# Routing the payload lists with VectorE's second inputs in PSUM and four columns side by side

## The edit

The ranks' four PSUM banks are idle while a list is routed. The payload values `vals` and the two tables of places (`near_r`, `near_c`) are copied there as pairs of 2-byte numbers read as one 4-byte number, and each of the five VectorE operations of a half then has one input in SBUF and one in PSUM. For the tables to fit, they and all the operands hold 4 columns side by side where they held 8. The offsets of the values change so that no half of a pair is zero, with the same sum in the end.

```diff
@@ -236,7 +236,7 @@
         nc, i = self.nc, self.i
         ctx, sb, ps, sem = self.scope()
         with ctx:
-            T8, HT = 8, 32
+            T8, HT = 4, 32
             key, oth = sb("key", [P, 3, FT], I32), sb("oth", [P, FT], I32)
             hi = sb("hi", [P, FT], BF16)
             mask = [sb(f"mask{n}", [P, FT], BF16) for n in range(4)]
@@ -255,7 +255,7 @@
             ended, gsum = sb("ended", [P, GC, NB]), sb("gsum", [P, GC])
             places_r, places_c = sb("iotar", [P, P, T8], BF16), sb("iotac", [P, SLOTS, T8], BF16)
             chunk = sb("chunk", [P, MC])
-            rb, cb, vals = sb("rb", [P, FT], BF16), sb("cb", [P, FT], BF16), sb("vals", [P, 3, FT], BF16)
+            rb, cb = sb("rb", [P, FT], BF16), sb("cb", [P, FT], BF16)
             stage = sb("stage", [P, SETS[2], 3, SLOTS])
             dsum = sb("dsum", [P, SETS[2], MC])
             below = sb("below", [P, 5, MC, NB + 1])
@@ -273,6 +273,10 @@
             Q = spare[:, 2 * RN + 2 * VN:2 * RN + 2 * VN + VN // 3].rearrange("p (a c b) -> p a c b", a=HT // T8, b=T8)
 
             rank = [ps(f"rank{n}", [P, FT]) for n in range(2)]
+            held = [x[:, :].bitcast(BF16) for x in rank]
+            vals = [held[0][:, 0:FT], held[0][:, FT:2 * FT], held[1][:, 0:FT]]
+            near_r = held[1][:, FT:FT + P * T8].rearrange("p (r b) -> p r b", b=T8)
+            near_c = held[1][:, FT + P * T8:FT + (P + SLOTS) * T8].rearrange("p (c b) -> p c b", b=T8)
             ptot = ps("ptot", [P, 512])
             small = ps("small", [P, 512])
             routed = [ps(f"routed{n}", [P, 512]) for n in range(2)]
@@ -628,6 +632,8 @@
                     src = key[:, 0, 0:w] if g == 1 else oth[:, :]
                     m2, m3, f = mi[:, 0:w], mj[:, 0:w], posf[:, 0:w]
 
+                    c(v.tensor_copy(near_r.bitcast(F32), places_r[:, :, :].bitcast(F32)))
+                    c(v.tensor_copy(near_c.bitcast(F32), places_c[:, :, :].bitcast(F32)))
                     c(v.tensor_copy(m2, f))
                     c(v.tensor_scalar(m3, m2, 2, P - 1, ALU.logical_shift_right, ALU.bitwise_and))
                     c(v.tensor_copy(rb[:, 0:w], m3))
@@ -637,11 +643,14 @@
 
                     c(v.tensor_scalar(m2, src, N - 1, None, ALU.min))
                     c(v.tensor_scalar(m3, m2, P - 1, None, ALU.bitwise_and))
-                    c(v.tensor_scalar(vals[:, 1, 0:w], m3, float(-P), None, ALU.add))
+                    c(v.tensor_scalar(mask[1][:, 0:w], m3, float(P), None, ALU.add))
                     c(v.tensor_scalar(m3, m2, 7, None, ALU.logical_shift_right))
-                    c(v.tensor_scalar(vals[:, 0, 0:w], m3, float(-(NB - 1)), None, ALU.add))
+                    c(v.tensor_scalar(mask[0][:, 0:w], m3, float(-(NB + 1)), None, ALU.add))
                     c(v.tensor_scalar(m3, kk, P - 1, None, ALU.bitwise_and))
-                    c(v.tensor_scalar(vals[:, 2, 0:w], m3, float(-P), None, ALU.add))
+                    c(v.tensor_scalar(mask[2][:, 0:w], m3, float(-P), None, ALU.add))
+
+                    for q in range(3):
+                        c(v.tensor_copy(vals[q][:, 0:w].bitcast(F32), mask[q][:, 0:w].bitcast(F32)))
 
                     def keep(s):
 
@@ -659,12 +668,12 @@
                             return x[:, h * HT:(h + 1) * HT].rearrange("p (a b) -> p a b", b=T8).unsqueeze(2)\
                                 .to_broadcast([P, HT // T8, wide, T8])
 
-                        v.tensor_tensor(R[n % 2][:, :, :, :], places_r[:, :, :].unsqueeze(1).to_broadcast([P, HT // T8, P, T8]),
+                        v.tensor_tensor(R[n % 2][:, :, :, :], near_r.unsqueeze(1).to_broadcast([P, HT // T8, P, T8]),
                                         over(rb, P), ALU.is_equal)
-                        c(v.tensor_tensor(Q[:, :, :, :], places_c[:, :, :].unsqueeze(1).to_broadcast([P, HT // T8, SLOTS, T8]),
+                        c(v.tensor_tensor(Q[:, :, :, :], near_c.unsqueeze(1).to_broadcast([P, HT // T8, SLOTS, T8]),
                                           over(cb, SLOTS), ALU.is_equal))
                         for q in range(3):
-                            ins = v.tensor_tensor(V[n % 2][:, q, :, :, :], Q[:, :, :, :], over(vals[:, q, :], SLOTS), ALU.mult)
+                            ins = v.tensor_tensor(V[n % 2][:, q, :, :, :], Q[:, :, :, :], over(vals[q], SLOTS), ALU.mult)
                         c(ins)
                         dve.sem_inc(s_rv, 1)
                         halves[0] += 1
```

## What the kernel has to compute

```python
edge_index = jnp.stack([src, dst])                        # 106250 edges
x = x + _L0_gnn_ref(_layernorm(x), edge_index, edge_attr_32, ...)   # sums by src: list 0
...
x = x + _L1_gnn_ref(_layernorm(x), ..., src, dst)         # attention by dst: list 1
x = x + _L1_ffn_ref(_layernorm(x)[None], ..., L1_ffn_edge_index)[0] # 131072 edges, by dst: list 2

# in each graph part, for example
ex = jnp.exp(e - emax[dst])
denom = jax.ops.segment_sum(ex, dst, num_segments=n)
out = jax.ops.segment_sum(hp[src] * alpha[:, None], dst, num_segments=n)
```

## Baseline

| what | before |
|---|---|
| time, median of 3 runs | 7529.46 us |
| the profiled execution: its time, its span | 7504.89 us, 7503.1 us |
| routing of list 1 (26 halves): first `R` to last copy of the result | 311.6 to 624.6 us |
| routing of list 2 (32 halves): the same | 840.8 to 1224.0 us |
| matmuls of the routing (L463) | 1856, median 547 ns each, one starting every 0.37 us |
| VectorE's `R` (L662), `Q` (L664), each `V` (L667), medians | 2291, 1284, 1301 ns |
| GpSimd's indirect DMAs of the attributes (L340) | 832, median 972 ns, busy 983.2 us, first at 82.7 us, last at 1318.1 us |
| granted clock of TensorE in the routing, share of full speed | 0.50 |

### One profiled run, no edit

The page is one execution under the profiler, slowest core; times in us unless marked ns, Lnnn a source line. Parts: engine busy times, 40 slices in busy tenths (PEclk is TensorE's granted clock), DMA queues, the critical chain, the costliest instruction groups (busy, mean ns, idle before and its releaser), DMA issues. The chain is left out here.

```text
span 7503.1 us, 121197 instructions
## 1 busy us (share of the span) xinstructions
PE 5403.8 (72%) x27581; PEld 3244.1 (43%) x27581; DVE 5507.1 (73%) x19032; ACT 3618.6 (48%) x11575; POOL 4472.6 (60%) x4467
## 2 busy tenths in 40 slices
PE   6697695896599995666666566666646777777777
PEld 4333232793255563444444444444422444444435
DVE  8867765895322226777777777777768999999987
ACT  0000000342122222777777377777736888888862
POOL 4788788775150001777777177777716777777740
PEclk8656555897699997999999799999977999999979
DMA  6111112220100002444445244444422111111114
GB/s 146 25 21 23 24 21 52 49 55 9 31 4 0 0 0 64 108 108 108 109 108 106 66 108 106 108 107 108 106 28 44 28 28 28 28 28 27 28 28 127
DMA packets 558836, 431.49 MB, mean 58 GB/s; under 512 B 348740, under 2 KB 491572, under 8 KB 558132
## 3 DMA queue, kind: packets, MB, share of 16 engines
q0 software_dynamic: 172192, 285.97, 17.2%
q1 hardware_dynamic: 348308, 120.28, 6.9%
q10 hardware_dynamic: 37632, 17.48, 1.0%
HBM read 345.08 MB, written 79.02 MB: 57 GB/s over the span
## 5 line engine op out<-in xcount | busy, mean ns | idle before, releaser
L1081 POOL DMA_INDIRECT G<-tab_gat,pay x1880 | 1807.5, 961 | 1484.1 <-DMA pay<-pay_sorted 912.0
L1081 POOL DMA_INDIRECT G<-tab_rt,pay x1236 | 1172.4, 949 | 598.5 <-issue 301.2
L340 POOL DMA_INDIRECT attr_sorted<-rows,pos x832 | 983.2, 1182 | 328.1 <-issue 252.8
L1101 PE MATMUL pA<-identb,G 128*20 128x128 bf16 (+1 forms) x3116 | 395.2, 226 | 947.4 <-DMA G<-tab_gat,pay 824.5
L1155 PE MATMUL pU<-G,PM 128*128 128x257 f32 x3760 | 1008.3, 392 | 2.5 <-DVE acc L1468 2.4
L1101 PEld LDWEIGHTS pA<-identb,G 128*20 128x20 bf16 (+1 forms) x3116 | 167.1, 92 | 1475.4 <-DMA G<-tab_gat,pay 1210.2
L1200 ACT ACTIVATE aT<-pA 20x256 bf16<-20x256 bf16 (+1 forms) x1249 | 526.2, 421 | 560.4 <-PE pA L1101 553.3
L463 PE MATMUL routed<-X 128*128 128x204 bf16 x1856 | 681.4, 548 | 117.1 <-DVEq L669 117.1
L741 POOL DMA_INDIRECT pay_sorted<-pay,pos x493 | 503.3, 1021 | 367.5 <-POOLq L133 190.5
L1371 DVE TENSOR_REDUCE mt<-pW 128x4 f32<-128x2048 f32 x309 | 705.6, 2284 | 12.5 <-PE pW L1119 12.2
L1155 PEld LDWEIGHTS pU<-G,PM 128*128 128x128 f32 x3760 | 663.8, 197 | 59.1 <-ACT PM L1252 2.4
(11 more groups left out here) (393 smaller groups left out, 12482.0 us busy)
## 6 DMA issues: line engine op xcount, KB each, us to landing
G<-tab_gat,pay POOLq DMA_INDIRECT x1880
G<-tab_rt,pay POOLq DMA_INDIRECT x1236, 2.4
expert_parts<-pos SPq DMA_DIRECT2D x144, 128.0 KB, 1.7
yl<-expert_parts SPq DMA_DIRECT2D x36, 512.0 KB, 4.0
attr_sorted<-zattr SPq DMA_DIRECT2D x1, 16896.0 KB, 55.7
rows<-attr_sorted ACTq DMA_DIRECT2D x256, 66.0 KB
attr_sorted<-rows,pos POOLq DMA_INDIRECT x832, 2.2
rows<-in_edge_attr_dram SPq DMA_DIRECT2D x51, 256.0 KB, 3.9
```

What stands on the lines that cost most here:

```text
L340: pool.indirect_dma_start(out=self.attr_sorted, out_offset=bass.IndirectOffsetOnAxis(ap=pos0[:, t:t + 1], axis=0), in_=rows[:, j, k, :], i ...
L1081: pool.indirect_dma_start(out=G[:, j, k, 0:R], out_offset=None, in_=table, in_offset=bass.IndirectOffsetOnAxis(ap=pay[:, g % (2 * PART), k ...
L1101: ins = nc.tensor.transpose(pA[j % len(pA)][:, k * P:(k + 1) * P], parts[:, k, 0:ROWS], self.identb[:, :])
```

## Measured

Faster: a run takes 1.7% less time than it did.

The changed kernel takes 7397.97 us (median of 4 runs, 7393.55 to 7402.64) against 7526.07 us for the kernel before (7520.33 to 7534.14): a ratio of 0.9829, 95% interval 0.9812 to 0.9846, 128 us by the medians. The profiled execution's span is 7396.4 us where it was 7503.1 us, 107 us less.

The account below looks back on a forecast made before the run. GpSimd's DMA chain was taken to set the sorting block's end, at 1319 us, falling to near 1210 us if VectorE also ended by then. Sum: 7529 - 107 = 7422 us, range 7400 to 7500 us.

Parts of the forecast that it names:

- main mechanism: In routing: with one VectorE input in PSUM, holds of GpSimd's DMAs, about 115 us, go; GpSimd finishes near 1210 us.
- VectorE at half its rate: Routing: PSUM input means one element per cycle, 14 us a half, routings 120 us longer, 7610 us; slower 0.14.
- TensorE's speed-up: Routing matmuls: elements 8 bytes apart, not 16, are read faster, at 9 us a half or less, from 12.
- the gain of that case: Sorting block: if TensorE doesn't speed up, VectorE's end near 1280 us caps the gain at 40 us.
- VectorE's end: Sorting block: faster matmuls bring it 150 us forward; it must come by about 1210 us as well.
- the sum: Whole kernel: 107 us taken off 7529 us, giving 7422 us.

## Looking back

### Why the prediction was wrong, though its main mechanism held

I forecast 7422 us, at the least 7400 us, and faster with a chance of 0.80. It came to 7398 us: the right way, but 24 us below the forecast and 2 us below the range.

**The main cause is as forecast: VectorE no longer holds up GpSimd.** An indirect DMA is held when GpSimd is busy with it beyond its usual 0.97 us, until about 0.84 us after the end of a VectorE operation. Routing goes by 58 halves, each of 32 columns of edges; in each VectorE builds the operand `R` with one operation and the operand V with three. GpSimd's 832 indirect DMAs set the end of the sorting block, and their busy time fell from 983.2 to 871.7 us, the block's last DMA came 112 us earlier, and the traced span is 107 us shorter. I had put the holds in the routing at 115 us and the block's end near 1210 us; counted one by one the holds were 114 us before and nothing after, and the block ended at 1207 us. That it is the two inputs in SBUF, and not the shorter routing, is shown by the kernel with four columns side by side alone: its routing was as short as in the changed one, its DMAs were held in every half (996.9 us busy), and its last DMA came at 1331 us. Putting only R's table back into SBUF brought 65.7 us of holds back, putting only V's three values back 68.9 us, each beside exactly the operations that had two inputs in SBUF again. The Trainium skill ("VectorE: DVE Perf Modes", section "Two Vector instructions with no wait between them") has an operation's second SBUF input read through an interface shared with GpSimd; the traces agree: 58 of 58 `R` held a DMA with two inputs in SBUF, 0 of 58 with one in PSUM.

**VectorE at half its rate did not come.** The strongest way to the other side that I named was a VectorE slowed to one element per cycle by an input in PSUM; I gave slower a chance of 0.14. `R`'s 4096 elements took 2291 ns (median) with both inputs in SBUF and 2291 ns with one in PSUM. The Trainium skill's perf-mode tier table ("VectorE: DVE Perf Modes") puts tensor_tensor with any PSUM operand at 1x; for 2-byte inputs this measurement decides otherwise.

**TensorE's speed-up was needed.** I said 9 us a half or less; it is 6.1 us, down from 11.9 for the 32 matmuls, and VectorE's 7.5 us now sets a half's length. Without it, with the inputs in PSUM alone, the matmuls stayed at 0.37 us each, VectorE ended at 1282.7 us, about the 1280 us I had named, and that set the block's end: a ratio of 0.989 to the kernel before where the whole change has 0.9829. I had capped the gain of that case at 40 us; by the traces it was 42 us (a span of 7461.5 against 7503.1 us), but by the medians on one chip 88 us (7462 against 7551 us). The matmuls take half the time because their elements lie 8 bytes apart, not 16: they start every 0.185 us instead of every 0.367 us, also in the kernel with four columns alone, which differs from the kernel before in nothing else. The Trainium skill ("SBUF — State Buffer", section "Door 1: The DMA port swizzle") says that full bandwidth needs at least two accesses to each 16-byte line; the two spacings agree.

**VectorE's end came forward by 107 us, not the 150 us I forecast**, for a reason I did not see: after the routing it waits for a load that SyncE issues behind the attributes' loads, which keep GpSimd's pace (140 us of idle time). It cost nothing, as GpSimd still ended 37 us later.

**The step that failed is the sum, 7529 - 107 = 7422 us.** Its 107 us came from one trace (the block's end from 1319 to 1210 us is 109 us; the sum takes 2 us less) and were taken off the median of other executions; by the medians the time fell by 128 us. The trace was of an execution of 7504.89 us, below all three of the timed ones (7520 to 7534 us), so it was a quick one, and my range allowed 22 us on that side when the gap between the traced and the timed executions alone was 25 us. The traces bear the 107 us out: the changed kernel's span is 107 us shorter than that of the trace that I read, and 105 and 113 us shorter than those of two more traces of the kernel before. With the inputs in PSUM alone it was the same, 42 us by the traces and more by the medians. So the gain was sized for executions that were quicker than the timed ones.

Why the timed executions of the kernel before (7517 to 7564 us) were all longer than the three traced ones (7503 to 7512 us) stays open, and with it at least 15 of the 128 us. The holds differ from execution to execution, 114, 121 and 125 us in the three traces, and put the block's last DMA 112 to 125 us later than in the changed kernel. But the stretch behind the last DMA varied as well, by 14 us, and the execution with 125 us of holds had the shortest span of the three. What points to the holds is the scatter: over 4 runs each, the two kernels without holds in the routing spread over 9 us, the kernel with R's table back in SBUF over 24 us, and the kernel before over 14 us, and over 41 us in 13 runs on one chip. This is argued and not shown.

### What to carry to other kernels

Where GpSimd issues DMAs beside VectorE, look at its longest instructions: if they end just behind the end of a VectorE operation with two inputs in SBUF, moving one input to an idle PSUM bank can free GpSimd at no cost to these operations, here 2-byte inputs at the same 2291 ns; the copies into PSUM delayed list 1's routing by about 3 us (first `R` at 314.2 us, and at 311.4 us with four columns alone). Lifting one engine's hold-ups pays only down to the next engine's end: here the gain needed the matmuls' closer spacing as well, and the two parts alone gave ratios of 0.997 and 0.989 where together they gave 0.983, each to the kernel before timed beside it. Before a gain read from one trace is taken off a median, compare that execution's own time with the timed ones, and widen the range on the side where they differ.

### What the runs showed of the hardware that was not expected

How much VectorE holds GpSimd up depends on how the two patterns meet, not on how long the operations last: R alone (2.29 us a half) cost 65.7 us, the three V alone (3.7 us a half) 68.9 us, all five operations together 114 to 127 us. `Q`, the operation between them, at 1.28 us as long as one DMA with its gap, ended no hold in the kernel before: in the half whose `R` starts at 1200.86 us, for one, the DMA after the hold behind `R` started at 1204.29 us, and `Q` was over at 1204.34 us.

The matmuls' time did not follow the granted clock. Windows of the changed kernel with PE's busy time, its matmuls and the granted clock (third column from the right):

```profile
321.50:327.00 5.50, 5.46 (x30) 0.50 0.16 30
347.60:350.80 3.20, 2.73 (x15) 1.00 0.07 14
```

The first 30 matmuls of the routing, right after a stretch in which TensorE had waited 56 us, ran at 0.50 of full speed, the last 15 of a later half at 1.00: 0.18 us each at both levels. With elements 16 bytes apart the clock stayed at 0.50, the lower of its two levels (1.2 GHz of 2.4), through the whole routing, so the matmuls' 0.367 us there were measured at that level alone.

Operations with a single tensor input hold GpSimd too. Timeline of the kernel before, while list 2 is counted:

```profile
656.05 19.49 DVE L530 TENSOR_SCALAR mask<-hi,iota 128x1024 bf16<-128x1024 bf16 x49
...
659.33 16.32 POOL L340 DMA_INDIRECT attr_sorted<-rows,pos  x1 [0.30 <-issue]
```

One DMA lasted 16.32 us and ended 0.12 us after the last of the 49 masks, which ran one right behind the other. About 63 us of holds outside the routing are left in the changed kernel (871.7 us less 832 times 0.972 us).
